# Attention with the values stationary in four 32-column strips

**Profiler page.** One profiled execution on the slowest core, in us unless ns is written; L12 is line 12 of the kernel. 1 busy time (PEld: TensorE's weight loads), 2 busy tenths in 40 slices (PEclk: granted clock), 3 DMA queues, 4 the chain that ended last, 5 costly groups with the idle time before them and its releaser, 6 DMA issues. The chain is left out here.

```text
span 3646.4 us, 55683 instructions
## 1 busy us (share of the span) xinstructions
PE 2822.8 (77%) x20305; PEld 2381.4 (65%) x20368; DVE 1928.0 (53%) x3138; ACT 1767.9 (48%) x3686; POOL 1376.6 (38%) x740
## 2 busy tenths in 40 slices
PE   1598868888888869950999946599999984399990
PEld 1497735666666658950888844488888874288880
DVE  7753228888888975450333345455555644133323
ACT  1343438888888955310544412355655641244430
POOL 7110039888888951026333143000000003613317
PEclk9798979999999989955999977799989985699995
DMA  6112643222332311043222256544434434322326
GB/s 223 58 40 66 202 86 77 57 63 69 74 82 71 72 58 41 30 162 113 79 92 88 66 162 207 135 97 84 98 84 88 94 83 144 109 77 79 96 66 184
DMA packets 288898, 351.64 MB, mean 96 GB/s; under 512 B 29733, under 2 KB 230222, under 8 KB 286004
## 3 DMA queue, kind: packets, MB, share of 16 engines
q1 hardware_dynamic: 272708, 313.60, 30.9%
q0 software_dynamic: 12288, 31.60, 2.8%
q10 hardware_dynamic: 3696, 3.67, 0.3%
HBM read 234.11 MB, written 116.40 MB: 96 GB/s over the span
## 5 line engine op out<-in xcount | busy, mean ns | idle before, releaser
L909 POOL TENSOR_TENSOR mam_dBu<-mam_Bq,mam_dtu 128x1024 f32<-128x1024 f32 x256 | 603.2, 2389 | 38.1 <-DVE mam_h L1070 18.8
L1070 DVE TENSOR_TENSOR_SCAN mam_h<-mam_dA_ps,mam_h_last,mam_dBu 128x512 f32<-128x512 f32 x384 | 466.1, 1265 | 63.7 <-ACT mam_dA_ps L969 40.2
L1167 PE MATMUL mam_hT_ps<-g_ident,mam_h 128*128 128x128 f32 x2048 | 331.5, 298 | 74.6 <-ACT mam_hT L982 71.8
L1167 PEld LDWEIGHTS mam_hT_ps<-g_ident,mam_h 128*128 128x128 f32 x2048 | 273.1, 196 | 164.2 <-ACT mam_hT L982 119.0
L969 ACT ACTIVATE mam_dA_ps<-mam_dt,g_neg_A 128x512 f32<-128x512 f32 x512 | 364.4, 712 | 20.1 <-DVE mam_h L1070 18.9
L1610 ACT ACTIVATE expert_hid_high<-expert_h_ps,expert_b 128x512 fp32r<-128x512 f32 x256 | 176.1, 688 | 371.0 <-PE expert_h_ps L95 353.2
L982 ACT COPY mam_hT<-mam_hT_ps 128x512 f32<-128x512 f32 x512 | 307.3, 601 | 63.7 <-PE mam_hT_ps L1167 63.5
L2188 ACT ACTIVATE att_probs<-att_S_ps,att_shift 128x256 f32<-128x256 f32 x512 | 235.7, 474 | 173.3 <-DVE att_shift L2093 173.3
L1293 POOL TENSOR_TENSOR route_rstd<-route_mv,g_minus_half 128x4 f32<-128x4 f32 x16 | 19.4, 1214 | 788.0 <-DVE route_mv L1319 788.0
L99 DVE TENSOR_TENSOR expert_hid_low<-expert_h_ps,expert_hid_high 128x512 fp32r<-128x512 f32 x256 | 177.1, 692 | 236.6 <-ACT expert_h_ps L1610 236.6
L93 PE MATMUL expert_y_ps<-expert_w_high,expert_hid_high 128*128 128x256 f32 x1024 | 287.9, 281 | 0.0
(11 more groups left out here) (292 smaller groups left out, 7113.6 us busy)
## 6 DMA issues: line engine op xcount, KB each, us to landing
mam_Bq<-bc_T SPq DMA_DIRECT2D x32, 1024.0 KB, 12.6
att_Kw<-k_parts SPq DMA_DIRECT2D x128, 256.0 KB, 5.0
proj_T<-inp_o SPq DMA_DIRECT2D x16, 1024.0 KB, 6.2
slots<-g_zeros SPq DMA_DIRECT2D x32, 512.0 KB, 7.6
expert_w<-in_fc_T_dram SPq DMA_DIRECT2D x16, 1024.0 KB, 6.8
expert_x<-slots SPq DMA_DIRECT2D x32, 512.0 KB, 5.2
expert_w<-in_fc_dram SPq DMA_DIRECT2D x16, 1024.0 KB, 9.4
done<-expert_y SPq DMA_DIRECT2D x32, 512.0 KB, 3.2
```

Of the source, the lines that this page charges most:

```text
L909: nc.gpsimd.tensor_tensor(dBu[b // 2 % NB][:], Bq[q][:, m:m + 2, :], dtu[:, k:k + 1, :].to_broadcast([P, 2, BLK]), ALU.mult)\
L1070: nc.vector.tensor_tensor_scan(h[U % NH][:, m, :], dA_ps[b % NA][:], dBu[b // 2 % NB][:, m % 2, :], first, ALU.mult, ALU.add).then_inc(s[" ...
L1167: t = nc.tensor.transpose(hT_ps[e % NP][:, j * P:(j + 1) * P], flat[:, tile * QS + j::NTB], g["ident"][:])
```

**Old kernel.**

| what | value |
|---|---|
| time, median of 3 runs | 3642.09 us (3641.97 to 3645.39) |
| the profiled execution | 3648.19 us, its span 3646.4 us |
| mean granted TensorE clock of it | 0.879 |
| TensorE (PE) busy | 2822.8 us, 77% of the span |
| weight loads (PEld) busy | 2381.4 us, 65% |
| VectorE (DVE) busy | 1928.0 us, 53% |
| ScalarE (ACT) busy | 1767.9 us, 48% |

**Task.**

```python
x = x + 0.5 * ffn0(layernorm(x)); x = x + mamba(layernorm(x)); x = x + 0.5 * ffn0(layernorm(x))
x = x + 0.5 * experts(layernorm(x))
x = x + attention(layernorm(x))        # the block of this case
x = x + 0.5 * experts(layernorm(x))

def attention(x, w_qkv, w_out):        # WINDOW = 128, STRIDE = 64, 16 heads, HEAD_DIM = 16
    causal, local, strided = cols <= rows, abs(rows - cols) <= WINDOW, cols % STRIDE == 0
    mask = causal & (local | strided)
    q, k, v = heads(x @ w_qkv.T)
    attn = softmax(where(mask, q @ k.T * HEAD_DIM ** -0.5, -inf))
    return merge(attn @ v) @ w_out.T
```

**Change tried.** The values get a row of ones behind each head's 16 channels (17 columns a head). In the value product they become the stationary operand, 32 columns of them, written to one of four strips of 32 PSUM partitions, and the transposed probabilities stream with 128 columns. The ones give the softmax denominators, so the row sums on ScalarE and VectorE are gone. The output is now held transposed: it is copied to SBUF, transposed back (`flatten_O`), normalised, and then transposed and projected as before. These steps are spread over the next two tiles. TensorE's loop over the tiles is unrolled.

```diff
+VW, STRIP = HD + 1, P // 4
+VROW = HEADS * VW
 SPAD = SEQ + P
 GH = 4
 NGR = HEADS // GH
+
+
+def value_rows(v):
+
+    return v[:, 0:BATCH * (QT + 1) * VROW].rearrange("p (t h w) -> p t h w", h=HEADS, w=VW)
 
...
+            nc.gpsimd.memset(value_rows(qkv["v"])[:, :, :, HD], 1.0).then_inc(padded, 1)
+            nc.gpsimd.memset(qkv["v"][:, BATCH * (QT + 1) * VROW:], 0.0).then_inc(padded, 1)
             for b in range(BATCH):
-                nc.gpsimd.memset(qkv["v"][:, b * (QT + 1), :], 0.0).then_inc(padded, 1)
+                nc.gpsimd.memset(value_rows(qkv["v"])[:, b * (QT + 1), :, 0:HD], 0.0).then_inc(padded, 1)
...
-                    nc.vector.tensor_copy(qkv["v"][:, bass.ds(i * TPB + (b + 1 + 2 * m), 2), :], v_ps[m][:])\
-                        .then_inc(v_taken, 1)
+                    nc.vector.tensor_copy(value_rows(qkv["v"])[:, bass.ds(i * TPB + (b + 1 + 2 * m), 2), :, 0:HD],
+                                          v_ps[m][:].rearrange("p t (h d) -> p t h d", h=HEADS)).then_inc(v_taken, 1)
...
-        vrows = [r.sb(f"vrows{b}", [P, NGR, GH * HD]) for b in range(BATCH)]
-        Vs = [r.sb(f"Vs{b}", [P, NGR, GH * HD]) for b in range(BATCH)]
+        vrows = [r.sb(f"vrows{b}", [P, NGR, GH, VW]) for b in range(BATCH)]
+        Vs = [r.sb(f"Vs{b}", [P, NGR, GH, STRIP]) for b in range(BATCH)]
...
+        OU = r.sb("OU", [P, NGR, P])
...
-        O_ps = r.ps("O_ps", [P, BLK])
+        O_ps = r.ps("O_ps", [P, NGR, P])
...
-                with eng.Fori(0, QT // 2 - 1) as i:
+                if b == 0:
+                    tile(1, 1, 0)
+                    tile(2, 0, 0)
+                with eng.Fori(1 if b == 0 else 0, QT // 2 - 1) as i:
...
-                wait(sp, "o_ready", t)
-                sp.dma_start(xr[:], x_in[bass.ds(t * P, P), :]).then_inc(s["xr_in"], 16)
-                if not is_first(t):
-                    sp.dma_start(x_out[bass.ds((t - 1) * P, P), :], o[:]).then_inc(s["stored"], 16)
+                if not is_first(t, 2):
+                    sp.wait_ge(s["o_ready"], t - 1)
+                    sp.dma_start(xr[:], x_in[bass.ds((t - 1) * P, P), :]).then_inc(s["xr_in"], 16)
+                    sp.dma_start(x_out[bass.ds((t - 2) * P, P), :], o[:]).then_inc(s["stored"], 16)
...
-            def denominators(t, p):
-                dve.wait_ge(s["str_exp"], t + 1)
-                nc.vector.tensor_reduce(den_s[:], probs_s[:].rearrange("p (h k) -> p h k", h=HEADS), AX.X, ALU.add)\
-                    .then_inc(s["sums"], 1)
-                dve.wait_ge(s["sums"], 2 * t + 1)
-                dve.wait_ge(s["exp_done"], GH * NGR * (t + 1))
-                nc.vector.tensor_tensor(den_s[:], den_s[:], den[p][:], ALU.add).then_inc(s["sums"], 1)
-                dve.wait_ge(s["sums"], 2 * t + 2)
+            def take_O(t):
+                dve.wait_ge(s["O_ready"], t + 1)
+                wait(dve, "O_flat", t)
+                nc.vector.tensor_copy(OU[:], O_ps[:]).then_inc(s["O_taken"], 1)
+
+            def normalise(t):
+                dve.wait_ge(s["O_flat"], t + 1)
                 wait(dve, "on_ready", t)
-                nc.vector.reciprocal(rden[:], den_s[:]).then_inc(s["dens"], 1)
-
-            def normalise(t):
-                dve.wait_ge(s["O_ready"], t + 1)
-                dve.wait_ge(s["dens"], t + 1)
+                sums = T_ps[1][:].rearrange("p (h w) -> p h w", w=STRIP)
+                nc.vector.reciprocal(rden[:], sums[:, :, HD]).then_inc(s["rdens"], 1)
+                dve.wait_ge(s["rdens"], t + 1)
                 wait(dve, "O_turned", t)
-                nc.vector.tensor_tensor(on[:].rearrange("p (h d) -> p h d", h=HEADS),
-                                        O_ps[:, 0:D].rearrange("p (h d) -> p h d", h=HEADS),
+                nc.vector.tensor_tensor(on[:].rearrange("p (h d) -> p h d", h=HEADS), sums[:, :, 0:HD],
                                         rden[:].unsqueeze(2).to_broadcast([P, HEADS, HD]), ALU.mult)\
                     .then_inc(s["on_ready"], 1)
 
@@ -2132,7 +2148,7 @@
                 dve.wait_ge(s["out_ready"], t + 1)
                 dve.wait_ge(s["xr_in"], 16 * (t + 1))
                 wait(dve, "stored", 16 * t)
-                nc.vector.tensor_tensor(o[:], T_ps[1][:, 0:D], xr[:], ALU.add).then_inc(s["o_ready"], 1)
+                nc.vector.tensor_tensor(o[:], T_ps[0][:, 0:D], xr[:], ALU.add).then_inc(s["o_ready"], 1)
...
+                    if gr == 3 and not is_first(t):
+                        normalise(t - 1)
                     if gr:
                         take_PT0(t, gr - 1)
                     elif not is_first(t):
                         take_PT0(t - 1, NGR - 1)
-                        denominators(t - 1, 1 - p)
+                        if not is_first(t, 2):
+                            output(t - 2)
                     if gr == 1 and not is_first(t):
-                        normalise(t - 1)
-                    if gr == 3 and not is_first(t):
-                        output(t - 1)
+                        take_O(t - 1)
...
-            def exps(t, p, gr):
+            def exps(t, gr):
                 act.wait_ge(s["shifts"], t * NGR + gr + 1)
                 wait(act, "turned0", (t - 1) * NGR + gr + 1)
                 wait(act, "turned1", (t - 1) * NGR + gr + 1)
-                if gr == 0:
-                    wait(act, "dens", t - 1)
                 for h in range(GH):
                     hh = gr * GH + h
                     nc.scalar.activation(probs[gr][:, h, :], S_ps[gr % 2][:, h, :], ACT.Exp,
-                                         bias=shift[:, hh:hh + 1], scale=0.25,
-                                         accum_out=den[p][:, hh:hh + 1]).then_inc(s["exp_done"], 1)
+                                         bias=shift[:, hh:hh + 1], scale=0.25).then_inc(s["exp_done"], 1)
 
             def exp_strided(t):
                 act.wait_ge(s["str_shifted"], t + 1)
                 wait(act, "str_turned", t)
-                wait(act, "dens", t)
...
-                    if not is_first(t):
-                        if gr == 1:
-                            take_PTs(t - 1)
-                        if gr == 3:
-                            take_OT(t - 1)
+                    if gr == 1 and not is_first(t):
+                        take_PTs(t - 1)
+                    if gr == 0 and not is_first(t, 2):
+                        take_OT(t - 2)
                     if gr < NGR - 1:
-                        exps(t, p, gr + 1)
+                        exps(t, gr + 1)
                     elif not is_last(t):
-                        exps(t + 1, 1 - p, 0)
+                        exps(t + 1, 0)
...
+                    if gr == 0:
+                        wait(pe, "o_ready", t - 1)
                 else:
                     wait(pe, "PT1_taken", t * NGR + gr)
                     if gr == 0:
                         wait(pe, "PTs_taken", t)
                     if gr == 2:
-                        wait(pe, "o_ready", t)
+                        wait(pe, "on_ready", t)
+                    if gr == 3:
+                        wait(pe, "OT_taken", t)
...
-                    wait(pe, "on_ready", t)
+                    wait(pe, "O_taken", t)
                 for c in range(2):
                     for h in range(GH):
-                        hh = gr * GH + h
-                        m = nc.tensor.matmul(O_ps[:, hh * HD:(hh + 1) * HD], PT[gr % 2][:, c, h, :],
-                                             qkv["v"][:, bass.ds(t + (b + c), 1), hh * HD:(hh + 1) * HD]
-                                             .rearrange("p a d -> p (a d)"),
-                                             start=(gr == 0 and c == 0 and h == 0), stop=False, skip_group_check=True)
+                        m = nc.tensor.matmul(O_ps[h * STRIP:(h + 1) * STRIP, gr, :],
+                                             qkv["v"][:, bass.ds((t + (b + c)) * VROW + (gr * GH + h) * VW, STRIP)],
+                                             PT[gr % 2][:, c, h, :],
+                                             start=(gr == 0 and c == 0), stop=False, skip_group_check=True)
...
-                    m = nc.tensor.matmul(O_ps[:, gr * GH * HD:(gr + 1) * GH * HD], PTs[:, gr, :], Vs[b][:, gr, :],
+                    m = nc.tensor.matmul(O_ps[:, gr, :], Vs[b][:, gr].rearrange("p h w -> p (h w)"), PTs[:, gr, :],
                                          start=False, stop=True, skip_group_check=True)
...
                 m.then_inc(s["O_ready"], 1)
 
-            def turn_O(t, last):
+            def flatten_O(t, taken):
+                pe.wait_ge(s["O_taken"], t + 1)
+                pe.wait_ge(s["PT1_taken"], taken)
+                for gr in range(NGR):
+                    m = nc.tensor.transpose(T_ps[1][:, gr * P:(gr + 1) * P], OU[:, gr, :], g["ident"][:])
+                m.then_inc(s["O_flat"], 1)
+
+            def turn_O(t, taken):
                 pe.wait_ge(s["on_ready"], t + 1)
-                if not last:
```

(96 more changed lines are left out.)

**Predicted.** TensorE's list of work was taken to bound the attention. Per tile, 3.0 us saved less 0.6 for transposes, 0.8 for mode changes and 0.3 for waits left 1.3 us; x 32 = 42 us, so 3600 us, range 3545 to 3695.

**Outcome.** New time over old: 0.9681, so faster.

The changed kernel takes 3530.67 us (median of 4 runs, 3524.59 to 3534.07), the kernel before 3643.74 us in the same comparison. The ratio is 0.9681, with a 95% interval from 0.9654 to 0.9707: 113 us faster.

The account below looks back on a forecast made before the run.

Parts of the forecast that it names:

- TensorE bounds the attention before: Attention tiles: TensorE, busy 96.35 of 100 us, sets the pace at 20.6 us a tile, and VectorE waits for its scores.
- sixteen records take half, near 1.1 us: Value product on four strips: neighbouring products overlap, near 1.1 us in place of 1.87, so 3.0 us less a tile.
- Changing between strips and the full array: TensorE's mode changes around the value products: estimated 0.1 us each, eight a tile, 0.8 us added.
- Four transposes of the output more a tile: Added TensorE work in each attention tile: four transposes of O, at most 0.63 us.
- New waits: Attention tiles: new waits for T_ps[1], which now carries the flattening too, give back 0.3 us of the remaining 1.6.
- the clock, a term put at nothing: TensorE in the attention: granted clock noted as 0.94 over 2400 to 2500 us, with no gain or loss forecast from it.
- The shorter softmax gives nothing directly: ScalarE and VectorE in the attention: their shorter softmax saves no time directly, as TensorE's list of work moves the end.
- The way to the other side: Value products: strips do not overlap, sixteen records take 2.2 us, each tile grows 2.3 us, 3716 us; slower had chance 0.32.

**Why the prediction was wrong: the direction held, the overlap was mis-sized and the clock was left out.**

**The main cause.** Value products that write different strips of 32 columns run side by side. On four strips their records (a product of a group of heads is sixteen) start in fours, 0.12 us apart; on one strip they start one by one, 0.111 us apart. With all heads of a group on one strip, and everything else kept, the kernel took 3613.6 us in place of 3530.7: 83 us of the gain are this overlap. The remaining 30 us are the balance of two things. The kernel before with 128 streamed columns in its value products in place of 16, and nothing else changed, took 3604.3 us against 3647.4 (the median of before in that comparison), and its granted clock in the attention was 1.00 in place of 0.94, while its tiles at the full clock were no shorter: the clock is worth some 43 us. Against that kernel the new form without the overlap costs 3613.6 - 3604.3 = 9 us. As steps from one kernel to the next the three add up by construction, to 43 - 9 + 83 = 117 us; compared directly, the change gave 113.

**TensorE bounds the attention before: right in the main.** It was busy 96.35 of 100 us. Unrolling its loop alone gave 3643.75 us, no difference. But its wait for ScalarE's copy, 0.7 us a tile, was on the path too, as the kernel without row sums shows below.

**The first step that failed: sixteen records take half, near 1.1 us, because each overlaps only its neighbour.** That was an assumption, and was named as one. Measured are 1.93 us on one strip, 1.07 on two and 0.64 on four. The 1.1 us of the forecast is what two strips give. Counted from start to start, as TensorE's list goes, the product and its surroundings fell from 1.70 us (2607.36 to 2609.06 in the kernel before) to about 0.67: 0.58 us to the next transposition and 0.09 ahead of it. That is 4 x 1.03 = 4.1 us a tile less, mode changes included. The forecast had 3.0 less 0.8, 2.2 us a tile.

**Changing between strips and the full array costs 0.1 us each time, eight times a tile: of the right size.** The 0.67 us less four steps of 0.12 us leave about 0.2 us for the two changes of a product; this is an estimate, no run took the changes away. The loads pause 0.17 us ahead of a strip product and 0.20 behind it, much of it under products that still run; the Trainium skill, "TensorEngine Tiling (Array Packing)", Key Properties, speaks of a drain at a change of mode, and these pauses agree with one.

**Four transposes of the output more a tile, 0.6 us: right.** They take 0.60 us, 0.43 from start to start.

**New waits give 0.3 us a tile back: too little.** TensorE's waits went from 21.8 us (0.7 a tile) to 66.0 us (2.1 a tile), 1.4 more, for VectorE's normalising and its strided shift above all. At the full clock the tile so lost 4.1 - 0.4 - 1.4 = 2.3 us; the traces give 19.06 (the kernel before with 128 streamed columns) less 16.83 (the changed kernel), 2.23.

**The second step that failed: the clock, a term put at nothing.** The profile showed 0.94 beside the busy time, and the sum treated it as given. Streaming 128 columns in place of 16 in the kernel before, more work in the same records, raised it to 1.00 and took 43 us off. Leaving out the row sums there, which shortened one wait of TensorE from at most 0.9 to 0.5 us, raised it to 1.00 as well, and took 59 us off. Either change alone was enough.

**The sum with the measured terms.** The overlap brought 4.1 - 2.2 = 1.9 us a tile more than forecast, 61 us; the waits took 1.1 us a tile more, 35 us; the clock brought 43. With the smaller terms left as forecast, that turns 3600 into 3600 - 61 + 35 - 43 = 3531 us, and 3530.7 were measured; that close a meeting is partly luck, as the medians of the kernel before alone differ by 5 us (3642.1 and 3647.4). The two errors in the tiles partly cancel, to 26 us, so of the 69 us between forecast and time the clock is the larger part. The range missed by 14 us; without the clock's 43 it would have held the time.

**"The shorter softmax gives nothing directly": right for the changed kernel, incomplete for the one before.** With the sums put back the changed kernel took 3530.2 us, no difference, at a clock of 1.00. In the kernel before they were worth 59 us: about 16 by the shorter wait, which is what it was faster than the kernel with 128 streamed columns at the same clock, and 43 by the clock.

**The way to the other side, strips that do not overlap, priced at 3716 us.** (The tile was meant to grow by 2.3 us; the word "gains" is a slip.) It was tried: with one strip the records took 1.93 us, inside the 2.2 us named as the limit, but the kernel took 3613.6 us, not 3716. The longer product fills the waits, which are down to 0.5 us, and the clock was at 1.00.

**Left open.** The spreading of a tile's end over two tiles was not tried alone. With one strip TensorE waits 0.5 us in all in the spread order, where the kernel before waits 21.8 us; whether the new order or the shorter softmax took these waits away is not shown, and what they are worth is hidden in the net 9 us above. Why the clock falls in the kernel before is shown by when, not by how: ten falls in its tiles, each 2.3 to 2.9 us after the end of a wait of TensorE, during the value product or the strided product; the other 16 such waits brought none. The changed kernel has waits as long, and its clock does not fall.

**What to carry to other kernels.**

A matrix product with a small output side can make that side the stationary operand and spread its products over all four strips of 32 PSUM partitions. Count the strips, not the neighbours, when you size the gain: here four gave 0.64 us, two 1.07 and one 1.93. Where a profile shows a busy TensorE and a granted clock under 1.00, price the clock as a term of its own, since a change to the work or to a wait can bring it back, as two did here; unrolling the loop did not. And when the bounding engine's list shrinks by a fifth, look for the next waits first; here half of a further saving on it (5.2 us of product for 2.5 us of tile) was already lost in them.

**What the runs showed of the hardware that was not expected.**

- Records on one strip start 0.111 us apart, on two strips in pairs 0.114 us apart, on four strips in fours 0.12 us apart. Loads of 32 columns keep pace: sixteen in 0.38 us.
- A product of 16 records with 128-column loads takes 1.86 us with 16 streamed columns and 1.95 with 128: eight times the columns are nearly free.
- The granted clock fell to 0.50 in the kernel before and stayed there with TensorE busy throughout (6.00 of 6.00 us), although no wait from 2370 to 2900 us is longer than 0.9 us; in the changed kernel, busy 86.81 of 100 us and with waits of up to 1.1 us, it stayed at 1.00. The Trainium skill, "TensorE: Matmul & The Clock Gate", Part 1, puts the lower level down to idle time. The falls here do follow a short wait each, but more and longer waits did not bring one in the changed kernel, so idle time alone does not tell the two apart.
- Kernels whose clock falls in the tiles seem to scatter more: 3628.62 to 3656.09 us over 10 runs with the loop unrolled, against 3599.51 to 3605.72 over 4 runs with the 128 streamed columns.
